# A selective-scan phase on one core: a second PSUM accumulator for the summed states, u*dt computed at the half where it is used, and the projections placed three scans apart

## The chip, the cores and the metric

The kernel runs on one core of one Trainium2 chip. The core has a matrix engine (TensorE, PE in the profile), a vector engine (VectorE, DVE), an activation engine (ScalarE, ACT), a general engine (GpSimd, POOL) and DMA queues. SBUF and PSUM are its two on-chip memories. Each engine works through its own instruction stream in program order, and engines wait for one another on semaphores. The metric is the device time of the whole program in microseconds (us).

## The reference

One adaLN block over `x` of 32 sequences, 256 tokens and 128 channels. Its first part is a state-space layer, and only that part is touched here:

```
h  = layernorm(x) * (1 + ca) + sa
xz = h @ Wi.T + bi ;  x_in, z = halves of xz            # 256 channels each
u  = silu(causal_conv4(x_in) + conv_b)
dt = softplus(x_in[..., :32] @ Wdt.T + bdt)
A  = -exp(A_log)                                         # (256, 16)
for each token t:                                        # h0 = 0
    h = h * exp(dt_t[:, :, None] * A) + dt_t[:, :, None] * Bm * u_t[:, :, None]
    y = sum over the 16 states of h * Cm
out = (y * silu(z)) @ Wo.T + bo + x * mean(Dv)
x   = x + ga * out
```

Behind it come a second normalisation, attention, a router and a mixture of 8 experts, which the change leaves as they are.

## The kernel before

`scan_phase` holds the state-space layer. The 8192 tokens are cut into 8 groups (`NG`) of `GR` = 1024 tokens, four sequences each. A tile is 128 channels by 1024 tokens. The 256 inner channels are two halves `h`, each with 16 states, so a group has 32 items (`ITEMS`); item `j` is state `j % 16` of half `j // 16`. The word slot below means the turn `j` of an engine's loop over the items of a group.

Every item passes three engines. ACT makes the decay `a = exp(A * dt)` into a ring of `A_RING` = 6 buffers (line 473); decay `j` waits until scan `j - 6` has read its buffer. DVE runs the recurrence over the 1024 tokens as one scan instruction into a ring of `G_RING` = 4 buffers (line 723); scan `j` waits for decay `j` and for the sum of item `j - 4`. PE multiplies the scan's result by a diagonal matrix of `Cm * Bm` and accumulates it over the 16 items of a half in PSUM (`yp`, line 345). An fp32 matmul of 512 columns stands in the trace as two passes, so one item is 4 passes. When a half is complete, DVE multiplies `yp` by the gate `z` (line 674, `gate`). There is one `yp`, so the first sum of the next half waits for the gate.

The scan's second operand is `w = u * dt` (line 685, `drive`), held in PSUM for both halves. A constant `BIG` is then added to `dt` at the first token of each sequence (`set_first`, line 582), which makes the decay there zero and so starts the sequence from an empty state. `w` must be made from `dt` without it, so `set_first` waits for `w`.

The work that feeds the next group is woven into the slots of this one. PE runs the projections ("fronts") `h` (a transpose), `x0`, `x1`, `dt0`, `dt1`, `z0`, `z1` and the output projection `out`, all through one PSUM tile `fp`: `PE_AT` gives the slot in which PE issues each, just ahead of that slot's sum, and `AHEAD` how many groups ahead it works. Each front waits until ACT has drained the one before out of `fp`; ACT does so `LAG` = 7 slots later. ACT also makes the taps of the convolution (`TAP_AT`; the first tap of a half writes `u`, which the last `w` of that half must have read), the softplus in two passes over both halves (`EXP_AT`, `LN_AT`) and three silus between two table loads (`SILU_AT`). POOL adds the taps, finishes the softplus, adds the skip and output terms (through a tile `mix`) and normalises two groups ahead (`centre`, `normalise`; it uses `mix` too).

```
decay j : wait(act, scanned, g * ITEMS + j - A_RING + 1)
scan j  : dve.wait_ge(decay_ready, g * ITEMS + j + 1) ; wait(dve, summed, g * ITEMS + j - G_RING + 1)
front   : wait(pe, drained, unit[k, g])          # every front before it is drained
tap 0   : wait(act, w_ready, 2 * g)              # both w of the group before are made
```

Of the kernel before, what the change touches and what calls it, by code (L numbers as in the profile page):

```python
# [19 lines left out]
ALU = mybir.AluOpType  # L20
# [3 lines left out]
P = 128  # L24
# [180 lines left out]
def scan_phase(nc, t, sb, ps, sems, E):  # L205

    ITEMS = 2 * NST
    GT = GR // P
    PE_AT = {"out": 3, "x0": 5, "x1": 7, "dt0": 10, "dt1": 12, "z0": 15, "z1": 18, "h": 21}
    FRONT = ("h", "x0", "x1", "dt0", "dt1", "z0", "z1")  # L210
    AHEAD = {"out": -1, "h": 2}
    LAG = A_RING + 1
    TAP_AT = {13: (0, 0), 14: (0, 1), 15: (0, 2), 16: (0, 3), 18: (1, 0), 19: (1, 1), 20: (1, 2), 21: (1, 3)}
    EXP_AT, LN_AT, SILU_AT = PE_AT["dt1"] + LAG + 1, PE_AT["z1"] + LAG, PE_AT["z1"] + LAG + 1
    ROOT_AT = 12
    HALF1_AT, HALF0_AT, NEXT_AT = 1, NST + 1, 27
# [14 lines left out]
    with ExitStack() as st:  # L231
# [26 lines left out]
        pmod = yp[:, 0:6 * S]  # L258
        pdv = yp[:, CH:CH + 1]
        (con_in, x_first, x_next, x_late, xT_early, xT_late, small_in, weights_in, weights_late) = sems(  # L260
            st, "con_in", "x_first", "x_next", "x_late", "xT_early", "xT_late", "small_in", "weights_in", "weights_late")
        (c_silu, a_exp, mod_made, dv_made, cb_ready, step, mod_ready, ga_ready, skip_ready, diag_ready) = sems(
# [36 lines left out]
        def _(pe):  # L299
# [76 lines left out]
        def _(act):  # L376
# [35 lines left out]
            def make_tap(h, k, g):  # L412
                act.wait_ge(drained, unit[f"x{h}", g] + 1)
                src = xin[h][:, :, k:k + B]
                w = E.col("conv_w", h * 4 + k)
                if k == 0:
                    wait(act, w_ready, 2 * g)
                    dst = u[:, h, :].rearrange("p (s b) -> p s b", s=GS)
                    i = nc.scalar.activation(dst, src, ACT.Identity, bias=E.col("conv_b", h), scale=w)
                else:  # L420
                    n = (g - 1) * 6 + h * 3 + k - 1
                    wait(act, tap_added, n - 1)
                    dst = tap[n % 2][:].rearrange("p (s b) -> p s b", s=GS)
                    i = nc.scalar.activation(dst, src, ACT.Identity, scale=w)  # L424
                i.then_inc(tap_ready, 1)
# [100 lines left out]
        def _(pool):  # L526
# [13 lines left out]
            def centre(g):  # L540
                x = E.bufH[:, g * GR:(g + 1) * GR].rearrange("p (n d) -> p n d", d=D)
                c = xn[:].rearrange("p (n d) -> p n d", d=D)
                if g == 2:
                    pool.wait_ge(x_late, 16)
                fold(mix[:, 0:GR // 2].rearrange("p (n d) -> p n d", d=D // 2), x[:, :, 0:D // 2], x[:, :, D // 2:D])
                halve(mix[:, 0:GR // 2].rearrange("p (n d) -> p n d", d=D // 2), D // 4)
                nc.gpsimd.tensor_scalar(mean[:], mix[:, 0:GR // 2].rearrange("p (n d) -> p n d", d=D // 2)[:, :, 0],
# [65 lines left out]
            set_first(0, 0)  # L613
            for g in range(NG):
                set_first(g, 1)
                if g + 2 < NG:
                    centre(g + 2)
                if g > 0:
                    add_mix(g - 1)
                if g + 2 < NG:  # L620
                    normalise(g + 2)
                pool.wait_ge(drained, unit["h", g] + 1)
                add_skip(g)
                if g + 1 < NG:
                    add_taps(g + 1)
                    add_soft(g + 1)
                    set_first(g + 1, 0)
            add_mix(NG - 1)

        @block.vector  # L630
        def _(dve):
# [38 lines left out]
            def gate(g, h):  # L670
                dve.wait_ge(summed, g * ITEMS + (h + 1) * NST)
                if g > 0:
                    dve.wait_ge(filled, unit["out", g - 1] + 1)
                nc.vector.tensor_tensor(yg[h][:], yp[:], z[(2 * g + h) % 3][:], ALU.mult).then_inc(gated, 1)  # L674

            def drive(g, h):
                if g > 0:
                    dve.wait_ge(dt_added, 2 * (g - 1) + h + 1)
                else:
                    dve.wait_ge(soft_ready, 1)  # L680
                    dh = dt[0][:, h, :]
                    nc.vector.tensor_tensor(dh, dh, soft[:, h, :], ALU.add).then_inc(soft0_added, 1)
                    dve.wait_ge(soft0_added, h + 1)
# [926 lines left out]
```

## Time and profile before

| | |
|---|---|
| time before | 1595.92 us, median of 3 runs (1595.73 to 1599.86) |
| the profiled execution | 1597.63 us, its span 1595.8 us |
| PE, DVE, ACT, POOL busy in the span | 77%, 66%, 53%, 48% |
| first scan, last scan | 55.0 us, 709.5 us |
| scans | 256, mean 2266 ns |
| sums | 1024 passes, mean 628 ns |

The profile is one execution. Its busy shares are means over the whole program, and the scan phase is a little over two fifths of it, so the timeline of that phase is what is to be read. A row of a timeline gives the start, the length, engine, line, operation, operands and count of a run of like instructions, and in brackets how long the engine had been idle and who released it. Records of neighbouring instructions on DVE and ACT overlap by some 0.1 us, so the distance from start to start is the cost of one in a row.

### The profile page before, as it was taken

To read this page: it belongs to the slowest core of one execution; us is meant where nothing else is said; L and a number is where in the kernel's file an instruction comes from. 1 tells how busy PE (TensorE), PEld (TensorE's weight loads), DVE (VectorE), ACT (ScalarE), POOL (GpSimd) and SP (SyncE) were. 2 spreads that over 40 slices of the span, in tenths; PEclk is the share of its full clock that TensorE was granted. 3 is DMA by queue.
4 is the path that set the end of the run, shared out by engine and by line. 5 is a ranking of instruction groups with operands and counts; after the bars stand their busy time and mean duration, and the time that the engine had idled before them with its cause. 6 is when DMAs were issued, how large, how long until landed. Compare 5 with 4: busy or idle time off the path is not lost. (4 is left out here: it accounts for less than half of the span.)

```text
span 1595.8 us, 22297 instructions
## 1 busy us (share of the span) xinstructions
PE 1226.9 (77%) x8384; PEld 709.0 (44%) x8384; DVE 1050.0 (66%) x1741; ACT 847.3 (53%) x1146; POOL 769.8 (48%) x654
## 2 busy tenths in 40 slices
PE   5698989898989999885568887744302999999943
PEld 2233333333333333334446555644201777767632
DVE  5789897979898999986836767667401334343323
ACT  3896969777786878526955655443101333322210
POOL 5353636262727333203222323047773788787880
PEclk8899999999998999996868999655555999999976
DMA  6000000000000000007500000001113455555437
GB/s 245 0 0 0 1 0 0 1 0 0 0 1 0 0 1 1 0 0 286 158 2 3 3 4 3 1 29 55 53 54 101 76 82 81 79 80 80 53 33 216
DMA packets 80461, 71.23 MB, mean 45 GB/s; under 512 B 7760, under 2 KB 70640, under 8 KB 79984
## 3 DMA queue, kind: packets, MB, share of 16 engines
q1 hardware_dynamic: 50928, 46.62, 9.6%
q0 software_dynamic: 27136, 19.15, 8.8%
q10 hardware_dynamic: 2304, 4.20, 0.7%
q8 instruction: 60, 0.98, 0.3%
q14 instruction: 33, 0.27, 0.1%
HBM read 28.99 MB, written 40.96 MB: 44 GB/s over the span
## 5 line engine op out<-in xcount | busy, mean ns | idle before, releaser
L723 DVE TENSOR_TENSOR_SCAN g<-a,w 128x1024 f32<-128x1024 f32 x256 | 563.5, 2266 | 47.3 <-PE yp L345 39.7
L345 PE MATMUL yp<-g,diag_cb 128*128 128x512 f32 x1024 | 493.0, 628 | 65.4 <-DVE yg L674 37.1
L345 PEld LDWEIGHTS yp<-g,diag_cb 128*128 128x128 f32 x1024 | 197.4, 200 | 350.2 <-issue 241.4
L473 ACT ACTIVATE a<-dt,A 128x1024 f32<-128x1024 f32 x256 | 287.5, 1144 | 109.4 <-DVE g L723 106.4
L1497 POOL DMA_INDIRECT sums<-eyo,etoken x160 | 249.0, 1556 | 46.2 <-issue 42.3
L1444 ACT ACTIVATE ehid<-e_pH 128x512 f32<-128x512 f32 x160 | 95.5, 597 | 211.6 <-PE e_pH L1426 211.6
L1309 POOL DMA_INDIRECT slots<-orows,oidx x128 | 123.1, 962 | 94.6 <-DVE oidx L1270 55.9
L1460 DVE TENSOR_SCALAR eyo<-e_pY,eweight 128x128 f32<-128x128 f32 x160 | 45.0, 344 | 186.9 <-DMA sums<-eyo,etoken 133.3
L1433 PEld LDWEIGHTS e_pY<-w,ehid 128*128 128x128 f32 x1280 | 149.1, 192 | 19.3 <-issue 18.6
L1426 PE MATMUL e_pH<-exT,w 128*128 128x512 f32 x320 | 147.1, 603 | 6.2 <-DVE exT L1452 6.2
L1433 PE MATMUL e_pY<-w,ehid 128*128 128x128 f32 x1280 | 149.5, 275 | 0.4 <-DVE eyo L1460 0.4
L571 POOL TENSOR_TENSOR u<-u,tap 128x1024 f32<-128x1024 f32 x42 | 99.1, 2359 | 52.5 <-ACT tap L424 49.2
L1020 POOL TENSOR_TENSOR sc<-sc,mx 128x1024 f32<-128x1024 f32 x32 | 60.5, 1912 | 128.7 <-DVE mx L1084 128.7
L582 POOL TENSOR_TENSOR dt<-dt,con 128x4 f32<-128x4 f32 x16 | 3.3, 203 | 204.0 <-DVE w L685 204.0
L1426 PEld LDWEIGHTS e_pH<-exT,w 128*128 128x128 f32 x320 | 58.5, 193 | 67.2 <-issue 66.8
L1418 PE MATMUL e_pX<-con,exr 128*128 128x128 f32 x160 | 25.0, 281 | 71.8 <-DMA exr<-slots 71.8
L1079 DVE STREAM_TRANSPOSE sc<-psL 128x2048 f32<-128x2048 f32 x16 | 37.1, 2317 | 64.6 <-PE psL L969 64.6
L325 PE MATMUL fp<-bufH,wi 128*128 128x512 f32 x128 | 67.2, 651 | 12.7 <-ACT mix L464 6.0
L1452 DVE COPY exT<-e_pX 128x512 f32<-128x512 f32 x40 | 27.4, 684 | 72.0 <-PE e_pX L1418 71.2
L589 POOL TENSOR_TENSOR bufX<-bufX,mix 128x1024 f32<-128x1024 f32 x8 | 18.9, 2362 | 88.8 <-ACT mix L464 88.8
L1029 ACT ACTIVATE kd<-psKV,con 128x256 f32<-128x256 f32 x64 | 25.1, 475 | 62.5 <-PE psKV L948 62.4
L577 POOL TENSOR_TENSOR dt<-dt,soft 128x1024 f32<-128x1024 f32 x14 | 32.8, 2366 | 50.0 <-ACT soft L443 50.0
(201 smaller groups left out, 1849.9 us busy)
## 6 DMA issues: line engine op xcount, KB each, us to landing
slots<-blank SPq DMA_DIRECT2D x20, 528.0 KB, 6.1
exr<-slots SPq DMA_DIRECT2D x40, 264.0 KB, 3.0
sums<-blank SPq DMA_DIRECT2D x13, 512.0 KB, 6.6
w<-in_w SPq DMA_DIRECT2D x16, 256.0 KB, 3.7
bufH<-sums SPq DMA_DIRECT2D x8, 512.0 KB, 7.1
out<-cfo ACTq DMA_DIRECT2D x16, 256.0 KB, 4.8
bufH<-in_x SPq DMA_DIRECT2D x1, 3072.0 KB, 14.6
bufX<-in_xT SPq DMA_DIRECT2D x1, 3072.0 KB, 21.9
```

The costliest lines, as they stand in the source:

```text
L325: i = nc.tensor.matmul(o, E.wi[:, m * P:(m + 1) * P], E.bufH[:, lo:lo + CH], start=True, stop=True)
L345: i = nc.tensor.matmul(yp[:, q * CH:(q + 1) * CH], E.diag_cb[:, h, n, :], g_[j % G_RING][:, q * CH:(q + 1) * CH], start=(n == 0), stop=(n ...
L473: nc.scalar.activation(a[j_ring(g, j)][:], dt[g % 2][:, h, :], ACT.Exp, scale=E.A[:, h, n:n + 1]).then_inc(decay_ready, 1)
L571: nc.gpsimd.tensor_tensor(u[:, h, :], u[:, h, :], tap[n % 2][:], ALU.add).then_inc(tap_added, 1)
L723: nc.vector.tensor_tensor_scan(g_[j % G_RING][:], a[j_ring(g, j)][:], w[:, h, :], 0.0, ALU.mult, ALU.add).then_inc(scanned, 1)
L1020: nc.gpsimd.tensor_tensor(x, x, mx[c % 2][:, at].unsqueeze(2).to_broadcast([P, HALF, S]), ALU.subtract).then_inc(shifted[h], 1)
L1309: pool.indirect_dma_start(t["slots"], bass.IndirectOffsetOnAxis(ap=idx[q % 2][:, k, j:j + 1], axis=0), rows[q % 2][:, j, :], None).then_in ...
L1426: nc.tensor.matmul(pH[:, f, :], w1[c.half()][:, f * P:(f + 1) * P], xT[c.par][:], start=True, stop=True).then_inc(hidden, 1)
L1433: i = nc.tensor.matmul(pY[c.par][:, j, :], hid[c.par][:, f, j * P:(j + 1) * P], w2[c.half()][:, f, :], start=(f == 0), stop=(f == 3))
L1444: nc.scalar.activation(hid[c.par][:, f, :], pH[:, f, :], ACT.Gelu).then_inc(active, 1)
L1460: i = nc.vector.tensor_scalar(yo[c.par][:, j, :], pY[c.par][:, j, :], weight[c.seat()][:, j:j + 1], None, ALU.mult)
L1497: pool.indirect_dma_start(t["sums"], bass.IndirectOffsetOnAxis(ap=token[c.seat()][:, j:j + 1], axis=0), yo[c.par][:, j, :], None, compute_ ...
```

## The change

Four things change, all in `scan_phase`.

1. `yp` becomes two tiles, one for each half, and `w` becomes one tile instead of one for each half.
2. `w` of a half is made right ahead of that half's first scan, at slots 0 and 16, instead of at slot 27 of the group before and slot 1. It is made in two instructions: the first tokens of the four sequences from a copy `lead` (POOL takes it before `BIG` is added), and the other 255 from `dt`. `w_ready` now counts two for each half, and the first tap of a half waits for the count of its own half.
3. The fronts stand at slots 4, 7, 9, 12, 15, 18, 21 and 24, `x0` and `x1` work two groups ahead, and the taps, softplus, silus and gates move with them.
4. POOL runs `centre` at the end of its turn, three groups ahead, and prepares `dt` for both halves at once.

```diff
-    PE_AT = {"out": 3, "x0": 5, "x1": 7, "dt0": 10, "dt1": 12, "z0": 15, "z1": 18, "h": 21}
+    PE_AT = {"out": 4, "h": 7, "dt0": 9, "dt1": 12, "z0": 15, "z1": 18, "x0": 21, "x1": 24}
-    AHEAD = {"out": -1, "h": 2}
+    AHEAD = {"out": -1, "h": 2, "x0": 2, "x1": 2}
-    TAP_AT = {13: (0, 0), 14: (0, 1), 15: (0, 2), 16: (0, 3), 18: (1, 0), 19: (1, 1), 20: (1, 2), 21: (1, 3)}
+    TAP_AT = {7: (0, 0), 8: (0, 1), 12: (0, 2), 13: (0, 3), 15: (1, 0), 16: (1, 1), 18: (1, 2), 19: (1, 3)}
-    HALF1_AT, HALF0_AT, NEXT_AT = 1, NST + 1, 27
+    HALF1_AT, HALF0_AT = 2, NST + 2
...
-        yp = ps(st, "yp", [P, GR])
-        w = ps(st, "w", [P, 2, GR])
+        yp = [ps(st, f"yp{i}", [P, GR]) for i in range(2)]
+        w = ps(st, "w", [P, GR])
...
-                    wait(pe, gated, 2 * g + h)
+                    wait(pe, gated, 2 * g + h - 1)
...
-            front("h", 1)
+            for k in ("h", "x0", "x1"):
+                front(k, 1)
...
-                    wait(act, w_ready, 2 * g)
+                    wait(act, w_ready, 4 * (g - 1) + 2 * h + 2)
...
             drain_h(1)
+            drain_x(0, 1)
+            drain_x(1, 1)
...
             def set_first(g, h):
-                pool.wait_ge(w_ready, 2 * g + h + 1)
+                if g > 0:
+                    pool.wait_ge(dt_added, 2 * (g - 1) + h + 1)
...
+                nc.gpsimd.tensor_copy(lead[g % 2][:, h], first).then_inc(lead_kept, 1)
...
             def drive(g, h):
...
+                dve.wait_ge(dt_set, 2 * g + h + 1)
                 dve.wait_ge(silu_ready, 3 * g + 1)
-                nc.vector.tensor_tensor(w[:, h, :], u[:, h, :], dt[g % 2][:, h, :], ALU.mult).then_inc(w_ready, 1)
+                wait(dve, scanned, g * ITEMS + h * NST)
...
+                nc.vector.tensor_tensor(wv[:, :, 0:1], uv[:, :, 0:1], lead[g % 2][:, h], ALU.mult).then_inc(w_ready, 1)
+                nc.vector.tensor_tensor(wv[:, :, 1:B], uv[:, :, 1:B], dv[:, :, 1:B], ALU.mult).then_inc(w_ready, 1)
...
                     if j % NST == 0:
-                        dve.wait_ge(w_ready, 2 * g + h + 1)
+                        drive(g, h)
+                        dve.wait_ge(w_ready, 2 * (2 * g + h + 1))
```

First place: ACT around the half of a middle group. Before, from the decay of slot 16 to the first tap of the second half (`xin1` is the second half of the projected input, `dt0` and `soft` take the two parts of the softplus of the next group out of `fp`).

```order
L473 ACTIVATE a4<-dt1,A 128x1024 [waits scanned,dt_set]
L424 ACTIVATE tap0<-xin0,cols 128x1024 [waits tap_added,drained]
L473 ACTIVATE a5<-dt1,A 128x1024 [waits scanned]
L434 ACTIVATE dt0<-fp,cols 128x1024 [waits dt_added,filled]
L435 ACTIVATE soft<-fp,cols 128x1024
L473 ACTIVATE a0<-dt1,A 128x1024 [waits scanned]
L419 ACTIVATE u<-xin1,cols 128x1024 [waits w_ready,drained]
```

Now, from the decay of slot 14 to that of slot 17.

```order
L476 ACTIVATE a2<-dt1,A 128x1024 [waits scanned]
L394 ACTIVATE bufH<-fp,mod 128x256 [waits filled]
L394 ACTIVATE bufH<-fp,mod 128x256 x3
L476 ACTIVATE a3<-dt1,A 128x1024 [waits scanned]
L422 ACTIVATE u<-xin1,cols 128x1024 [waits w_ready,drained]
L476 ACTIVATE a4<-dt1,A 128x1024 [waits scanned,dt_set]
L437 ACTIVATE dt0<-fp,cols 128x1024 [waits dt_added,filled]
L438 ACTIVATE soft<-fp,cols 128x1024
L427 ACTIVATE tap1<-xin1,cols 128x1024 [waits tap_added,drained]
L476 ACTIVATE a5<-dt1,A 128x1024 [waits scanned]
```

The decay with the wait for `dt_set` is the one of slot 16, the second half's first. The first tap of the second half stood two slots behind it and now stands one slot ahead of it, with its wait for `w_ready`, and the drain of `dt0` now comes behind that tap.

Second place: PE in the first half of a middle group (`yp0` is the first half's accumulator). Before, from the sum of slot 8 to that of slot 12.

```order
L345 MATMUL yp<-g0,diag_cb 128x512 x2
L345 MATMUL yp<-g1,diag_cb 128x512 x2
L321 MATMUL fp<-xin0,wdt 128x512 x2
L345 MATMUL yp<-g2,diag_cb 128x512 x2
L345 MATMUL yp<-g3,diag_cb 128x512 x2
L321 MATMUL fp<-xin0,wdt 128x512 x2
L345 MATMUL yp<-g0,diag_cb 128x512 x2
```

Now, the same slots.

```order
L347 MATMUL yp0<-g0,diag_cb 128x512 x2
L323 MATMUL fp<-xin0,wdt 128x512 x2
L347 MATMUL yp0<-g1,diag_cb 128x512 x2
L347 MATMUL yp0<-g2,diag_cb 128x512 x2
L347 MATMUL yp0<-g3,diag_cb 128x512 x2
L323 MATMUL fp<-xin0,wdt 128x512 x2
L347 MATMUL yp0<-g0,diag_cb 128x512 x2
```

`dt1` is the second of the two projections in each piece. It stays at slot 12, ahead of the sum of slot 12 (buffer `g0`), and `dt0` moves from slot 10 to slot 9.

Third place: DVE at the half. Before, from the scan of slot 15 to that of slot 18.

```order
L723 SCALAR_TENSOR_TENSOR g3<-a3,w 128x1024 [waits summed,decay_ready]
L723 SCALAR_TENSOR_TENSOR g0<-a4,w 128x1024 [waits summed,decay_ready,w_ready]
L723 SCALAR_TENSOR_TENSOR g1<-a5,w 128x1024 [waits summed,decay_ready]
L674 TENSOR_TENSOR yg0<-yp,z2 128x1024 [waits filled,summed]
L723 SCALAR_TENSOR_TENSOR g2<-a0,w 128x1024 [waits summed,decay_ready]
```

Now.

```order
L742 SCALAR_TENSOR_TENSOR g3<-a5,w 128x1024 [waits summed,decay_ready]
L701 TENSOR_TENSOR w<-u,lead1 128x4 [waits scanned,silu_ready,dt_set]
L702 TENSOR_TENSOR w<-u,dt1 128x4x255
L742 SCALAR_TENSOR_TENSOR g0<-a0,w 128x1024 [waits summed,decay_ready,w_ready]
L742 SCALAR_TENSOR_TENSOR g1<-a1,w 128x1024 [waits summed,decay_ready]
L742 SCALAR_TENSOR_TENSOR g2<-a2,w 128x1024 [waits summed,decay_ready]
L689 TENSOR_TENSOR yg0<-yp0,z2 128x1024 [waits filled,summed]
```

The two instructions that make `w` now stand between the scans of slots 15 and 16, and the gate one scan later.

## Rows read from the trace of the kernel before

**Rows 1.** The page: span.
```profile
span 1595.8 us, 22297 instructions
```
**Rows 2.** Groups of instructions by line, scan phase: busy, mean ns, idle before.
```profile
L723 DVE TENSOR_TENSOR_SCAN g<-a,w 128x1024 f32<-128x1024 f32 x256 | 563.5, 2266 | 47.3 <-PE yp L345 39.7 <-ACT a L473 7.4
L345 PE MATMUL yp<-g,diag_cb 128*128 128x512 f32 x1024 | 493.0, 628 | 65.4 <-DVE yg L674 37.1 <-DVE g L723 27.9
...
L674 DVE TENSOR_TENSOR yg<-yp,z 128x1024 f32<-128x1024 f32 x16 | 19.4, 1211 | 19.3 <-PE yp L345 19.3
...
L464 ACT ACTIVATE mix<-fp,skip,mod 128x256 f32<-128x256 f32 x32 | 15.4, 562 | 47.5 <-POOL var L558 25.2 <-PE fp L334 22.3
```
**Rows 3.** Timeline of DVE in one group, from its slot 1 to its slot 17.
```profile
309.47 1.20 DVE L674 TENSOR_TENSOR yg<-yp,z 128x1024 f32<-128x1024 f32 x1
310.58 1.23 DVE L685 TENSOR_TENSOR w<-u,dt 128x1024 f32<-128x1024 f32 x1
...
332.06 4.46 DVE L723 TENSOR_TENSOR_SCAN g<-a,w 128x1024 f32<-128x1024 f32 x2 [4.77 <-PE yp L345]
...
356.81 1.23 DVE L674 TENSOR_TENSOR yg<-yp,z 128x1024 f32<-128x1024 f32 x1 [2.30 <-PE yp L345]
```
**Rows 4.** Timeline of DVE: first and last w at slot 27, an unbroken stretch.
```profile
54.95 4.46 DVE L723 TENSOR_TENSOR_SCAN g<-a,w 128x1024 f32<-128x1024 f32 x2 [4.94 <-ACT a L473]
...
125.37 1.21 DVE L685 TENSOR_TENSOR w<-u,dt 128x1024 f32<-128x1024 f32 x1
...
628.30 1.21 DVE L685 TENSOR_TENSOR w<-u,dt 128x1024 f32<-128x1024 f32 x1
...
681.22 30.59 DVE L723 TENSOR_TENSOR_SCAN g<-a,w 128x1024 f32<-128x1024 f32 x14
```
**Rows 5.** Timeline of PE in the same group.
```profile
310.72 6.86 PE L345 MATMUL yp<-g,diag_cb 128*128 128x512 f32 x12 [3.49 <-DVE yg L674]
...
326.56 3.08 PE L325 MATMUL fp<-bufH,wi 128*128 128x512 f32 x4 [2.12 <-ACT mix L464]
...
346.01 1.98 PE L321 MATMUL fp<-xin,wdt 32*128 32x512 f32 x4
347.92 5.42 PE L345 MATMUL yp<-g,diag_cb 128*128 128x512 f32 x12
```
**Rows 6.** Timeline of ACT in the same group.
```profile
344.74 1.10 ACT L435 ACTIVATE soft<-fp,cols 128x1024 f32<-128x1024 f32 x1
345.74 1.14 ACT L473 ACTIVATE a<-dt,A 128x1024 f32<-128x1024 f32 x1
346.77 1.23 ACT L419 ACTIVATE u<-xin,cols 128x1024 f32<-128x1024 f32 x1
347.91 1.14 ACT L473 ACTIVATE a<-dt,A 128x1024 f32<-128x1024 f32 x1
```
**Rows 7.** Timeline of PE at the start, to the first sums.
```profile
37.73 3.38 PE L325 MATMUL fp<-bufH,wi 128*128 128x512 f32 x4 [2.21 <-ACT soft L435]
42.32 1.98 PE L325 MATMUL fp<-bufH,wi 128*128 128x512 f32 x4 [1.20 <-ACT z L410]
...
57.38 5.50 PE L345 MATMUL yp<-g,diag_cb 128*128 128x512 f32 x8 [10.78 <-DVE g L723]
```
**Rows 8.** Stretch at the first sums: busy of PE, PEld, DVE, ACT, POOL, then PE clock.
```profile
54.00:58.00 4.00, 0.62 (x1) 0.50 (x2) 3.05 (x2) 4.00 (x5) 0.00 (x0) 0.50 0.00 0
```
**Rows 9.** One line of DVE: ns least, median, most.
```profile
L703 DVE TENSOR_TENSOR g<-g,mod x2: 193/254/315, 14.6 to 16.0; 128x32 f32<-128x32 f32 x2
```
**Rows 10.** Timeline of ACT in that group: first and last of the silu block's instructions.
```profile
367.60 1.28 ACT L451 ACT_TABLE_LOAD   x1
...
372.72 1.28 ACT L455 ACT_TABLE_LOAD   x1
```
**Rows 11.** Timeline of ACT at the start, to the first decays.
```profile
51.88 1.93 ACT L391 ACTIVATE bufH<-fp,mod 128x256 f32<-128x256 f32 x4
53.69 8.42 ACT L473 ACTIVATE a<-dt,A 128x1024 f32<-128x1024 f32 x8
```

More of the change, by code:

```diff
@@ L208, in scan_phase @@
     GT = GR // P
-    PE_AT = {"out": 3, "x0": 5, "x1": 7, "dt0": 10, "dt1": 12, "z0": 15, "z1": 18, "h": 21}
+    PE_AT = {"out": 4, "h": 7, "dt0": 9, "dt1": 12, "z0": 15, "z1": 18, "x0": 21, "x1": 24}
     FRONT = ("h", "x0", "x1", "dt0", "dt1", "z0", "z1")
-    AHEAD = {"out": -1, "h": 2}
+    AHEAD = {"out": -1, "h": 2, "x0": 2, "x1": 2}
     LAG = A_RING + 1
-    TAP_AT = {13: (0, 0), 14: (0, 1), 15: (0, 2), 16: (0, 3), 18: (1, 0), 19: (1, 1), 20: (1, 2), 21: (1, 3)}
-    EXP_AT, LN_AT, SILU_AT = PE_AT["dt1"] + LAG + 1, PE_AT["z1"] + LAG, PE_AT["z1"] + LAG + 1
-    ROOT_AT = 12
-    HALF1_AT, HALF0_AT, NEXT_AT = 1, NST + 1, 27
+    TAP_AT = {7: (0, 0), 8: (0, 1), 12: (0, 2), 13: (0, 3), 15: (1, 0), 16: (1, 1), 18: (1, 2), 19: (1, 3)}
+    EXP_AT, LN_AT, SILU_AT = PE_AT["dt1"] + LAG + 1, PE_AT["dt1"] + LAG + 3, PE_AT["z1"] + LAG + 1
+    ROOT_AT = 3
+    HALF1_AT, HALF0_AT = 2, NST + 2
     EXP_LN = "natural_log_exp_and_others"
     unit, n_units = {}, 0
-    for k, g in [(k, 0) for k in FRONT] + [("h", 1)]:
+    for k, g in [(k, 0) for k in FRONT] + [("h", 1), ("x0", 1), ("x1", 1)]:
         unit[k, g] = n_units
@@ L248, in scan_phase @@
         dvm = sb(st, "dvm", [P, 1])
+        lead = [sb(st, f"lead{i}", [P, 2, GS, 1]) for i in range(2)]
         cut, parts = 0, {}
@@ L255, in scan_phase @@
         fp = ps(st, "fp", [P, GR])
-        yp = ps(st, "yp", [P, GR])
-        w = ps(st, "w", [P, 2, GR])
-        pmod = yp[:, 0:6 * S]
-        pdv = yp[:, CH:CH + 1]
+        yp = [ps(st, f"yp{i}", [P, GR]) for i in range(2)]
+        w = ps(st, "w", [P, GR])
+        pmod = yp[0][:, 0:6 * S]
+        pdv = yp[0][:, CH:CH + 1]
         (con_in, x_first, x_next, x_late, xT_early, xT_late, small_in, weights_in, weights_late) = sems(
@@ L272, in scan_phase @@
             "sk_made", "x1_ready")
+        (lead_kept,) = sems(st, "lead_kept")
         small = [(ct, "ct"), (wmod.rearrange("p (k d) -> p k d", k=6), "wmod"), (E.cols[:], "cols"),
@@ L344, in sum_states @@
                 for q in range(2):
-                    i = nc.tensor.matmul(yp[:, q * CH:(q + 1) * CH], E.diag_cb[:, h, n, :],
+                    i = nc.tensor.matmul(yp[h][:, q * CH:(q + 1) * CH], E.diag_cb[:, h, n, :],
                                          g_[j % G_RING][:, q * CH:(q + 1) * CH], start=(n == 0), stop=(n == NST - 1))
@@ L544, in centre @@
                     pool.wait_ge(x_late, 16)
+                else:
+                    pool.wait_ge(x1_ready, 2 * g - 5)
                 fold(mix[:, 0:GR // 2].rearrange("p (n d) -> p n d", d=D // 2), x[:, :, 0:D // 2], x[:, :, D // 2:D])
@@ L579, in set_first @@
             def set_first(g, h):
-                pool.wait_ge(w_ready, 2 * g + h + 1)
+                if g > 0:
+                    pool.wait_ge(dt_added, 2 * (g - 1) + h + 1)
+                else:
+                    pool.wait_ge(soft0_added, h + 1)
                 first = dt[g % 2][:, h, :].rearrange("p (s b) -> p s b", s=GS)[:, :, 0:1]
+                wait(pool, w_ready, 4 * (g - 2) + 2 * h + 2)
+                nc.gpsimd.tensor_copy(lead[g % 2][:, h], first).then_inc(lead_kept, 1)
+                pool.wait_ge(lead_kept, 2 * g + h + 1)
                 nc.gpsimd.tensor_tensor(first, first, E.const("big").unsqueeze(1).to_broadcast([P, GS, 1]),
@@ L613, in _ @@
             set_first(0, 0)
+            set_first(0, 1)
+            centre(2)
             for g in range(NG):
-                set_first(g, 1)
                 if g + 2 < NG:
-                    centre(g + 2)
+                    normalise(g + 2)
                 if g > 0:
                     add_mix(g - 1)
[L620 to L623, printed above, removed]
                 if g + 1 < NG:
@@ L627, in _ @@
                     set_first(g + 1, 0)
+                    set_first(g + 1, 1)
+                pool.wait_ge(drained, unit["h", g] + 1)
+                add_skip(g)
+                if g + 3 < NG:
+                    centre(g + 3)
             add_mix(NG - 1)
@@ L673, in gate, with add_first_soft @@
                     dve.wait_ge(filled, unit["out", g - 1] + 1)
-                nc.vector.tensor_tensor(yg[h][:], yp[:], z[(2 * g + h) % 3][:], ALU.mult).then_inc(gated, 1)
-            def drive(g, h):
[L677 to L683, printed above, removed]
+                nc.vector.tensor_tensor(yg[h][:], yp[h][:], z[(2 * g + h) % 3][:], ALU.mult).then_inc(gated, 1)
+            def add_first_soft(h):
+                dve.wait_ge(soft_ready, 1)
+                dh = dt[0][:, h, :]
+                nc.vector.tensor_tensor(dh, dh, soft[:, h, :], ALU.add).then_inc(soft0_added, 1)
+            def drive(g, h):
+                dve.wait_ge(dt_set, 2 * g + h + 1)
                 dve.wait_ge(silu_ready, 3 * g + 1)
-                nc.vector.tensor_tensor(w[:, h, :], u[:, h, :], dt[g % 2][:, h, :], ALU.mult).then_inc(w_ready, 1)
+                wait(dve, scanned, g * ITEMS + h * NST)
+                wv, uv, dv = [x.rearrange("p (s b) -> p s b", s=GS) for x in (w[:], u[:, h, :], dt[g % 2][:, h, :])]
+                nc.vector.tensor_tensor(wv[:, :, 0:1], uv[:, :, 0:1], lead[g % 2][:, h], ALU.mult).then_inc(w_ready, 1)
+                nc.vector.tensor_tensor(wv[:, :, 1:B], uv[:, :, 1:B], dv[:, :, 1:B], ALU.mult).then_inc(w_ready, 1)
             dve.wait_ge(x_first, 16)
@@ L714, in _ @@
             normalise(1)
-            drive(0, 0)
+            add_first_soft(0)
+            add_first_soft(1)
             for g in range(NG):
@@ L727, in _ @@
                             gate(g - 1, 1)
-                        drive(g, 1)
                     if j == HALF0_AT:
                         gate(g, 0)
-                    if j == NEXT_AT and g + 1 < NG:
-                        drive(g + 1, 0)
             gate(NG - 1, 1)
```

2 lines of the change are left out of this document (1 added, 1 removed).

## The prediction

> **What bounds the kernel now.** I read the page first, then the groups by line, then the timelines of DVE, PE and ACT over one middle group, and last the start. In the groups by line DVE's 256 scans are the largest item; DVE stood idle 47.3 us before them, 39.7 of it for PE's sums, and 19.3 us before the gates, also for PE [rows 2]. So DVE is the bound and PE ends its waits. Fourteen scans in a row take 30.59 us [rows 4]; without the tail of the last record, (30.59 - 0.08) / 14 = 2.18 us each. A gate costs 310.58 - 309.47 = 1.11 us and a w 1.1 us or so, from start to start [rows 3]. A group is 32 scans, 2 gates and 2 w: 69.8 + 2.2 + 2.2 = 74.2 us of DVE. Six groups, from slot 27 to slot 27, take 628.30 - 125.37 = 502.93 us [rows 4], 83.8 each, so 9.6 us of each are waits.
>
> The timelines tell where. PE cannot begin the second half's sums until the gate has read `yp`: it idled 3.49 us, and at the other gate DVE idled 2.30 us [rows 3, 5]. The fronts stand close between slots 3 and 18, and PE, with a front every two or three sums, runs out of the four buffers' slack: DVE once idled 4.77 us [rows 3]. ACT's drain of `out` waited 25.2 us in all for POOL's use of `mix` [rows 2], and PE's next front behind it 2.12 us [rows 5]. PE's clock pays too: 4 passes, 1.98 us at the full clock, took 3.08 after that wait [rows 5] and 3.38 after one of 2.21 at the start [rows 7].
>
> **What the change removes.** With two accumulators PE need not wait for the gate. Fronts three slots apart need 3 sums and a front, 16 passes of at most 5.42 / 12 = 0.45 us [rows 5], so 7.2 us against 3 scans of 6.5; over six fronts PE falls 4 us behind, which the ring of four (8.7 us) covers. `centre` at the end of POOL's turn frees `mix` before ACT needs it. I let all 9.6 us a group go.
>
> **What it adds on DVE.** Each w now stands between two scans that it depends on: the two records no longer overlap (0.08), each of two waits on DVE's own semaphore costs some 0.03, the record is 1.23 us [rows 3], and there is a small instruction of 4 columns. The nearest row for that, 32 columns, is 193 to 315 ns [rows 9]; I take 0.19, the least, since it is the smaller, and as bounds 0 and 0.315. That is 1.5 us a w, and 69.8 + 2.2 + 3.0 = 75.0 us a group. The Trainium skill (Perfetto Trace Analysis, Optimizing Scalar/DVE Operations) gives about 60 ns as the overhead of a DVE instruction on SBUF; by it the 14 or so small instructions would come to 1 us in place of 3.
>
> **What it adds between the engines.** Here is the term that decides. The first tap of the second half writes `u` and must wait for `w_ready` of its own half, 4g + 4, which DVE reaches only after scan 15. But ACT has the tap in slot 15, ahead of decay 16, and ACT runs up to six items ahead: it gets there about when DVE is at scan 10. It stands there while DVE goes through scans 10 to 15 and makes w. Queued behind the tap on ACT are decay 16 and the drain of `dt0`. Waiting for that drain is PE's front `dt1` at slot 12, and behind it, in program order, the sum of slot 12; and scan 16 needs the sum of slot 12. So the ring of four is used up when DVE arrives. From the end of scan 15:
>
> - w ready at 1.45;
> - ACT, after 0.1: the tap 1.14 (347.91 - 346.77), decay 1.03, relu 1.00 (as from the abs to its next), abs 1.10 [rows 6], so `fp` is free at 5.8;
> - PE, idle since about 10 us, does `dt1` and the sum, 8 passes. After an idle of 10.78 us eight passes took 5.50 us [rows 7], at a granted clock of 0.50 of full, which is 1.2 GHz [rows 8]. So 5.9 + 5.5 = 11.4.
>
> Scan 16 starts at 11.45 and DVE has stood idle 10.0 us. The bounds: all eight passes at the full clock, 2 x 1.98 less an overlap of 0.2, 3.7 us, stall 8.2; all at half, 2 x 3.38 = 6.8, stall 11.3.
>
> Two small ones follow. The gate of slot 18 finds the sum of slot 15 just made: 0.3 us. And ACT, without its lead, has from 5.8 us on 12 decays of 1.04 to 1.1, 3 taps, 3 more drains (`dt1` twice 1.0, `z0`, `z1`), exp and ln (1.8 and 1.9), and the silu block of 374.0 - 367.6 = 6.4 us [rows 10] before it drains `x0` in slot 28: 31 us, so at 37.0. PE then does `x1` and the sum of slot 24 (3.7 us), to 40.7, while DVE after 12 scans and a gate would be at scan 28 at 39.0. That is 1.5 us, taken as it comes; bounds 0 and twice that.
>
> So a group is 75.0 + 10.0 + 0.3 + 1.5 = 86.8 us, against 83.8.
>
> **The start.** `x0` and `x1` of group 1 are now projected and drained before the first decay. Drain of `h` ends at 53.8 [rows 11]; PE, idle 7 us by then, takes 3.38 for `x0`, ACT 1.1, PE 1.98 for `x1` after its wait of about 1.2 (the pair in rows 7 is the same pattern), ACT 1.0: the first decay starts near 61.7, not at 53.69 [rows 11]. That is 8.0 us; bounds 6.5 (both at full clock) and 9.5 (both at half).
>
> **The sum.** Six group lengths: 6 x 86.8 - 502.9 = +17.9. From the first scan to the first slot 27: 70.4 us before [rows 4]; now 28 scans 61.0, a w 1.5, a gate 1.1 and the stall 10.3 = 73.9: +3.5. After the last w of slot 27 nothing stalls (the last group feeds none), but the dearer w: +0.3. The start +8.0. Together +29.7. The rest of the program is the same instructions. The profiled execution's span of 1595.8 us [rows 1] becomes 1625.5, its own time 1597.6 becomes 1627.3; against the runs' median of 1595.92 I say **1625.6 us**.
>
> **The rivals.**
> - *The hold in slot 15 costs nothing* (the side that ends faster). If something makes ACT arrive there late, or the wait is met early, the 7 x 10.3 + 6 x 1.5 = 81.1 us fall away and 29.7 becomes -51.4: 1544.5 us. For it speaks that the same tap waited for nothing before [rows 6]; against it, that its count then was of the group before, and w is now made behind scan 15. It decides from where the group's stalls come below 11.8 - 29.7 / 7 = 7.6 us; the least I can make of them is 8.2. Chance 0.10.
> - *The clock stays up* through PE's wait, so each half costs 8.2: 7 x 1.8 less, and the 9 us of the second wait shrink to nothing as PE is less late: 1625.6 - 12.6 - 9 = 1604. Against it stands the row of 5.50 us. Chance 0.12.
> - *The second accumulator buys nothing*: after the hold PE is four sums late at half clock, and the gate of slot 18 waits for its sums as long as now, 2.30 us [rows 3], in each group, with the stall at its upper bound: +14 and +9, 1649 us. Beside this, the Trainium skill (TensorE: Matmul & The Clock Gate, HAM oscillation) tells of a matmul kernel whose PSUM double-buffering gave no further gain once its waits had been dealt with. Chance 0.13.
> - *No net effect*, the two sides cancelling within 5 us: 0.03.
> - The forecast itself, 1612 to 1636: 0.62.
>
> **How the numbers follow.** A change of under 0.3% (4.8 us) can't be told from none. Slower is the forecast, the slow rival and most of the warm-clock one: 0.85. Faster 0.11, the same 0.04. The range takes in the upper part of the warm-clock case and the lower part of the slow one: 1607 to 1642; inside it about 8 in 10.
>
> **What would show it.** In the profile after: DVE's idle before the scans over 70 us, most of it for PE's sums, in one wait of 8 to 11 us a group right behind w of slot 16; ACT idle 10 us or more before the first tap of the second half, released by w; PE idle about 10 us before `dt1`, released by ACT's abs, with clock 0.5 after it; no wait of PE for a gate; no wait of ACT for POOL's `var`; the first scan near 63. Wrong I am if ACT's tap in slot 15 stands no longer than before, if PE's `dt1` starts without that idle, or if group lengths fall to 76.

## The result and the profile after

The changed kernel takes 1658.66 us, median of 4 runs (1657.8 to 1660.64), against 1595.83 for the kernel before: 1.0388 times as long (95% interval 1.0372 to 1.0405), 62.8 us more. I had forecast slower by 29.7 us, 1607 to 1642. The direction held, the size did not, and the time lies outside the range.

The page and the groups by line of the scan phase, after (compare [rows 1, 2]):

```profile
span 1656.5 us, 22341 instructions
```
```profile
L742 DVE TENSOR_TENSOR_SCAN g<-a,w 128x1024 f32<-128x1024 f32 x256 | 562.8, 2266 | 116.8 <-PE yp L347 103.8 <-ACT a L476 12.7
L347 PE MATMUL yp<-g,diag_cb 128*128 128x512 f32 x1024 | 500.9, 639 | 30.9 <-DVE g L742 29.9
...
L323 PE MATMUL fp<-xin,wdt 32*128 32x512 f32 x64 | 49.2, 907 | 74.7 <-ACT soft L438 65.5 <-ACT bufH L394 7.9 <-ACT xin L406 1.2
...
L689 DVE TENSOR_TENSOR yg<-yp,z 128x1024 f32<-128x1024 f32 x16 | 19.4, 1212 | 6.4 <-PE yp L347 6.4
...
L422 ACT ACTIVATE u<-xin,cols 128x1024 f32<-128x1024 f32 x14 | 17.3, 1234 | 95.3 <-DVE w L702 95.3
...
L467 ACT ACTIVATE mix<-fp,skip,mod 128x256 f32<-128x256 f32 x32 | 15.4, 562 | 19.0 <-PE fp L336 19.0
```

DVE's wait for sums went from 39.7 to 103.8 us. What the change was to remove is gone: PE waits for no gate (37.1 before), ACT's drain of `out` for no `var` (25.2 before). In their place ACT waits 95.3 us for w ahead of the first tap of the second half, and PE 65.5 us for the drain of `dt0`.

The timeline of DVE over one middle group, start, length, and idle before in brackets:

```profile
423.08 0.17 DVE L701 TENSOR_TENSOR w<-u,lead 128x4 f32<-128x4 f32 x1
...
432.09 21.88 DVE L742 TENSOR_TENSOR_SCAN g<-a,w 128x1024 f32<-128x1024 f32 x10
456.96 2.29 DVE L742 TENSOR_TENSOR_SCAN g<-a,w 128x1024 f32<-128x1024 f32 x1 [2.99 <-PE yp L347]
459.78 4.46 DVE L742 TENSOR_TENSOR_SCAN g<-a,w 128x1024 f32<-128x1024 f32 x2 [0.54 <-PE yp L347]
464.38 0.17 DVE L701 TENSOR_TENSOR w<-u,lead 128x4 f32<-128x4 f32 x1
464.46 1.22 DVE L702 TENSOR_TENSOR w<-u,dt 128x1020 f32<-128x1020 f32 x1
477.73 2.29 DVE L742 TENSOR_TENSOR_SCAN g<-a,w 128x1024 f32<-128x1024 f32 x1 [12.05 <-PE yp L347]
...
485.48 1.23 DVE L689 TENSOR_TENSOR yg<-yp,z 128x1024 f32<-128x1024 f32 x1 [0.62 <-PE yp L347]
486.62 28.45 DVE L742 TENSOR_TENSOR_SCAN g<-a,w 128x1024 f32<-128x1024 f32 x13
515.21 0.17 DVE L701 TENSOR_TENSOR w<-u,lead 128x4 f32<-128x4 f32 x1
```

A group, w to w, is 515.21 - 423.08 = 92.1 us; I had said 86.8, and before it was 83.8 [rows 4]. There are two larger waits: 12.05 us at scan 16, and one that I had not forecast, 2.99 + 0.54 us at scans 13 and 14. The wait at scan 16 is 12.05 us in each of the seven groups that feed another. The last group, which feeds none, has no wait ahead of a scan:

```profile
695.96 0.17 DVE L701 TENSOR_TENSOR w<-u,lead 128x4 f32<-128x4 f32 x1
...
742.53 28.41 DVE L742 TENSOR_TENSOR_SCAN g<-a,w 128x1024 f32<-128x1024 f32 x13
```

The same half of the middle group on ACT and on PE:

```profile
450.55 1.15 ACT L476 ACTIVATE a<-dt,A 128x1024 f32<-128x1024 f32 x1
465.78 1.24 ACT L422 ACTIVATE u<-xin,cols 128x1024 f32<-128x1024 f32 x1 [14.08 <-DVE w L702]
466.93 1.13 ACT L476 ACTIVATE a<-dt,A 128x1024 f32<-128x1024 f32 x1
467.97 1.09 ACT L437 ACTIVATE dt<-fp,cols 128x1024 f32<-128x1024 f32 x1
468.96 1.09 ACT L438 ACTIVATE soft<-fp,cols 128x1024 f32<-128x1024 f32 x1
```
```profile
450.72 2.42 PE L323 MATMUL fp<-xin,wdt 32*128 32x512 f32 x4 [1.42 <-ACT bufH L394]
453.07 8.32 PE L347 MATMUL yp<-g,diag_cb 128*128 128x512 f32 x12
470.11 3.77 PE L323 MATMUL fp<-xin,wdt 32*128 32x512 f32 x4 [8.72 <-ACT soft L438]
473.82 8.19 PE L347 MATMUL yp<-g,diag_cb 128*128 128x512 f32 x12
```

The chain is the one forecast: ACT stands 14.08 us at the tap, then tap, decay, relu, abs, then PE's `dt1` and the sum of slot 12. But PE needs 477.7 - 470.1 = 7.6 us for those eight passes, where I took 5.5. And at 453.07 twelve passes take 8.32 us, where twelve at the full clock took 5.42 [rows 5], right behind a wait of 1.42 us for the drain of `h`. The stretches, in order busy of PE, PEld, DVE, ACT and POOL, then the granted clock:

```profile
424.00:450.00 26.00, 22.83 (x57) 9.43 (x55) 25.96 (x14) 17.45 (x21) 7.83 (x4) 1.00 0.00 0
452.00:458.00 6.00, 6.00 (x8) 2.19 (x7) 3.01 (x2) 0.00 (x0) 0.00 (x0) 0.51 0.00 0
466.00:478.00 12.00, 7.89 (x9) 3.01 (x10) 0.27 (x1) 12.00 (x12) 4.69 (x2) 0.50 0.00 0
```

Both stretches run at half the full clock, 1.2 GHz. The Trainium skill (TensorE: Matmul & The Clock Gate, The HAM clock gate) names half and full rate as the gate's two states; the trace agrees, with 0.50 and 1.00 wherever a stretch lies inside one level. The last but one group has no `h` front; its PE passes `dt0` without a wait, and DVE has no wait at its scan 13. In the first group PE waits 0.87 us at `dt0`, the clock stands at 0.50 from 87 to 90 us only, and DVE does not wait there either.

The start, on ACT and on DVE:

```profile
50.32 1.93 ACT L394 ACTIVATE bufH<-fp,mod 128x256 f32<-128x256 f32 x4
...
60.33 4.25 ACT L476 ACTIVATE a<-dt,A 128x1024 f32<-128x1024 f32 x4
```
```profile
61.56 34.95 DVE L742 TENSOR_TENSOR_SCAN g<-a,w 128x1024 f32<-128x1024 f32 x16 [12.67 <-ACT a L476]
```

### The profile page after: what moved, and what is told of

It reads as the page before. It is cut to its first block and busy times, and to the rows that moved or that the text cites. A ratio compares the mean times of both kernels' runs of the same rounds, so it can differ in the third digit from the quotient of the medians.

```text
span 1656.5 us, 22341 instructions
## 1 busy us (share of the span) xinstructions
PE 1251.9 (76%) x8384; PEld 718.3 (43%) x8384; DVE 1053.2 (64%) x1757; ACT 847.4 (51%) x1146; POOL 776.2 (47%) x670
## 5 line engine op out<-in xcount | busy, mean ns | idle before, releaser
L742 DVE TENSOR_TENSOR_SCAN g<-a,w 128x1024 f32<-128x1024 f32 x256 | 562.8, 2266 | 116.8 <-PE yp L347 103.8
L347 PE MATMUL yp<-g,diag_cb 128*128 128x512 f32 x1024 | 500.9, 639 | 30.9 <-DVE g L742 29.9
L347 PEld LDWEIGHTS yp<-g,diag_cb 128*128 128x128 f32 x1024 | 202.4, 204 | 327.0 <-issue 266.3
L323 PE MATMUL fp<-xin,wdt 32*128 32x512 f32 x64 | 49.2, 907 | 74.7 <-ACT soft L438 65.5
L1095 DVE STREAM_TRANSPOSE sc<-psL 128x2048 f32<-128x2048 f32 x16 | 37.1, 2317 | 64.3 <-PE psL L985 64.3
L422 ACT ACTIVATE u<-xin,cols 128x1024 f32<-128x1024 f32 x14 | 17.3, 1234 | 95.3 <-DVE w L702 95.3
L323 PEld LDWEIGHTS fp<-xin,wdt 32*128 32x128 f32 x64 | 14.7, 253 | 100.1 <-ACT soft L438 72.1
```

Of the source, the lines that this page charges most:

```text
L323: i = nc.tensor.matmul(o, E.wdt[:, h * P:(h + 1) * P], xin[0][0:DTR, 2 * n:2 * n + 2, DCONV - 1:PADB], start=True, stop=True)
L347: i = nc.tensor.matmul(yp[h][:, q * CH:(q + 1) * CH], E.diag_cb[:, h, n, :], g_[j % G_RING][:, q * CH:(q + 1) * CH], start=(n == 0), stop= ...
```

## The experiments

Kernels sent together share their runs of the kernel before, whose median was 1599.7 us beside the first four, 1597.4 beside the next four and 1599.1 beside the last two. Ratios are to these, with 95% intervals. A difference in us is one within such a set; a comparison across sets, with the changed kernel too, is one of ratios. Waits are from one profile of each.

**First set: what holds the group.** I call the stand of ACT at the tap in slot 15, with what it costs DVE at scan 16, the hold.

*Side tile.* The first tap of the second half goes to a tile of its own:

```diff
-                    wait(act, w_ready, 4 * (g - 1) + 2 * h + 2)
-                    dst = u[:, h, :].rearrange("p (s b) -> p s b", s=GS)
+                    wait(act, w_ready, 4 * (g - 1) + 2)
+                    dst = (yg[1][:] if h else u[:, 0, :]).rearrange("p (s b) -> p s b", s=GS)
...
-                        nc.gpsimd.tensor_tensor(u[:, h, :], u[:, h, :], tap[n % 2][:], ALU.add).then_inc(tap_added, 1)
+                        if h == 1 and k == 1:
+                            pool.wait_ge(w_ready, 4 * g)
+                        old = yg[1][:] if h == 1 and k == 1 else u[:, h, :]
+                        nc.gpsimd.tensor_tensor(u[:, h, :], old, tap[n % 2][:], ALU.add).then_inc(tap_added, 1)
```

> The first tap of the second half is written to yg1, which lies idle then, and GpSimd's first addition of that half reads it from there and writes u; so GpSimd waits for w of the second half, and ScalarE no longer does. Nothing else moves. If ScalarE's hold in slot 15 is the cause of VectorE's 12.05 us wait ahead of scan 16, 7 of them go: 1658.7 - 84 = 1574 us. If the 3.4 us wait at scan 13 of the first half is an aftermath of the hold as well, another 17 us go and the time is 1557. Rival: the 12 us come from TensorE's own load in the first half (fronts at slots 9 and 12), then the time stays above 1640.

1586.06 us, ratio 0.9916 (0.9891 to 0.9941), 0.8% below the kernel before. All the waits at scan 16 are gone, and GpSimd waits for w in ACT's place:

```profile
L581 POOL TENSOR_TENSOR u<-yg,tap 128x1024 f32<-128x1024 f32 x7 | 16.4, 2348 | 89.5 <-DVE w L705 89.5
```

So the hold is what the 12 us came from. The time lies above both numbers, since DVE still waits 36.2 us for sums, 11.6 at scan 13 of five groups and 24.6 at scan 28 of six:

```profile
341.10 6.64 DVE L745 TENSOR_TENSOR_SCAN g<-a,w 128x1024 f32<-128x1024 f32 x3 [2.34 <-PE yp L347]
...
380.89 8.82 DVE L745 TENSOR_TENSOR_SCAN g<-a,w 128x1024 f32<-128x1024 f32 x4 [4.30 <-PE yp L347]
```

The first is left of the 3.5 us, so about two thirds of that wait are no aftermath of the hold. The second is the wait at scan 28 that I had forecast for the changed kernel at 1.5 us and that does not occur there: while DVE stands 12 us at scan 16, ACT catches up, and that hides it. On PE it is a wait at `x1` for the drain of `x0`, with the clock at 0.67 from 376 to 380 us:

```profile
375.59 3.49 PE L327 MATMUL fp<-bufH,wi 128*128 128x512 f32 x4 [2.67 <-ACT xin L406]
```

*Side tile and `dt0` in slot 10:*

```diff
-    PE_AT = {"out": 4, "h": 7, "dt0": 9, "dt1": 12, "z0": 15, "z1": 18, "x0": 21, "x1": 24}
+    PE_AT = {"out": 4, "h": 7, "dt0": 10, "dt1": 12, "z0": 15, "z1": 18, "x0": 21, "x1": 24}
```

> The side tile as in the run before it, and dt0 in slot 10 in place of 9, so that it stands three slots behind h, and ScalarE has drained h when TensorE comes to it. If the wait of 1.4 us for that drain is what lets the granted clock fall to 1.2 GHz in the first half, the clock stays at 2.4 GHz there and the wait at scan 13 is gone: 17 us less than the side tile alone if it still has it, the same time if it has not. Rival: the clock falls because of the gaps around the gate in slots 0 to 4; then moving dt0 changes nothing.

1570.44 us, 0.9825 (0.9798 to 0.9851): 15.6 less than the side tile alone. That is near the 17, but only in part by the way forecast:

```profile
L745 DVE TENSOR_TENSOR_SCAN g<-a,w 128x1024 f32<-128x1024 f32 x256 | 561.4, 2263 | 32.0 <-PE yp L347 18.5 <-ACT a L476 13.0
```

No wait at scan 13 is left, which was 11.6 us and not 17 with the side tile. The waits at scan 28 fell as well, from 24.6 to 11.9 us, and 1.2 to 1.8 us came new at scan 16 in four groups, behind a wait of PE for the drain of `dt0`.

*Late taps*, with the silus two slots later:

```diff
-    TAP_AT = {7: (0, 0), 8: (0, 1), 12: (0, 2), 13: (0, 3), 15: (1, 0), 16: (1, 1), 18: (1, 2), 19: (1, 3)}
+    TAP_AT = {7: (0, 0), 8: (0, 1), 12: (0, 2), 13: (0, 3), 21: (1, 0), 22: (1, 1), 23: (1, 2), 24: (1, 3)}
-    EXP_AT, LN_AT, SILU_AT = PE_AT["dt1"] + LAG + 1, PE_AT["dt1"] + LAG + 3, PE_AT["z1"] + LAG + 1
+    EXP_AT, LN_AT, SILU_AT = PE_AT["dt1"] + LAG + 1, PE_AT["dt1"] + LAG + 3, PE_AT["z1"] + LAG + 3
```

> No side tile: the four taps of the second half stand in slots 21 to 24 in place of 15 to 19, and the silus in slot 28 in place of 26. ScalarE then comes to the first of them when VectorE is at scan 16 or so, and waits under 2 us. If the hold is the cause, as with the side tile: 1557 to 1575 us. If instead the crowding of ScalarE's work behind slot 20 matters, VectorE waits for decays in slots 26 to 31, 3 to 6 us a group, and it comes out at 1580 to 1615.

1565.29 us, 0.9794 (0.9766 to 0.9822): a table of slots alone undoes the hold. DVE waits 11.0 us in all for sums, at scan 13 of five groups, and does not wait for crowded decays.

*Fillers for PE ahead of `dt1`:*

```diff
+                                if k == "dt1":
+                                    for r in range(10):
+                                        nc.tensor.matmul(yp[1][:, (r % 2) * CH:(r % 2 + 1) * CH], E.ident,
+                                                         E.diag_cb[:, 0, 0:4, :], start=True, stop=True)
                                 front(k, of)
```

> The changed kernel with its hold, and ten more matmuls of 512 columns (20 passes) in slot 12 ahead of TensorE's wait for the drain of dt0, into the other accumulator, whose content is thrown away. They take 8.6 us of the 8.7 to 10.7 that TensorE stands idle there. If the part of the stall that I put at 5.5 us and that measures 7.6 is long because the clock has fallen to 1.2 GHz, the eight passes take 3.7 us, the stall falls from 12.05 to about 8.2, and 7 x 3.9 = 27 us go: 1632. Rival: the clock is not what makes them slow, or the fillers delay dt1: 1658 or more.

1644.54 us, 1.0302 (1.0261 to 1.0342). The wait at scan 16 is 8.46 us in five groups and 10.1 in two:

```profile
373.94 1.98 PE L323 MATMUL fp<-xin,wdt 32*128 32x512 f32 x4 [0.59 <-ACT soft L442]
375.85 5.42 PE L347 MATMUL yp<-g,diag_cb 128*128 128x512 f32 x12
```
```profile
370.00:380.00 10.00, 9.40 (x22) 3.79 (x21) 2.03 (x1) 10.00 (x11) 4.23 (x2) 1.00 0.00 0
```
```profile
377.97 6.64 DVE L746 TENSOR_TENSOR_SCAN g<-a,w 128x1024 f32<-128x1024 f32 x3 [8.46 <-PE yp L347]
...
410.27 8.82 DVE L746 TENSOR_TENSOR_SCAN g<-a,w 128x1024 f32<-128x1024 f32 x4 [4.55 <-PE yp L347]
```

So 3.6 us of the 12.05 are the clock, whose share I had mis-sized. In the two groups with 10.1 us PE still waited 2.1 us behind the fillers and the clock fell again. Only about half of the 27 us came out as time, 0.9% by the ratios: with a shorter hold the wait at scan 28 comes back, 1.3 to 4.6 us in six groups.

**Second set: the waits that are left, and the parts.**

*Side tile, `dt0` in slot 10, and the silus later:*

```diff
-    EXP_AT, LN_AT, SILU_AT = PE_AT["dt1"] + LAG + 1, PE_AT["dt1"] + LAG + 3, PE_AT["z1"] + LAG + 1
+    EXP_AT, LN_AT, SILU_AT = PE_AT["dt1"] + LAG + 1, PE_AT["dt1"] + LAG + 3, PE_AT["z1"] + LAG + 4
```

> The side tile and dt0 in slot 10, and the silus in slot 29 in place of 26, behind the drain of x0. In the run without this VectorE waits 4.2 us a group at scan 28, behind TensorE, which waits 2.4 us at x1 for the drain of x0 and then runs at 1.2 GHz. If the silu block of 6.4 us ahead of that drain is the cause, the wait goes: 6 x 4 = 24 us less, 1546. Rival: the wait only moves to the next front or to the gate of the group, then less than 8 us go.

1562.21 us, 0.9778 (0.9761 to 0.9795). The wait at scan 28 is gone in every group, so the silu block ahead of the drain of `x0` was its cause; 4.5 us of waits for sums remain. The gain over the side tile with `dt0` in slot 10 is 0.5%, some 7 us and not 24: there the wait was 4 us in two groups and 0.8 in four, 12 in all, so the expectation had taken its largest for its mean.

*Late taps and `dt0` in slot 10*, both edits as above:

> The late taps (slots 21 to 24, silus 28) and dt0 in slot 10. With the late taps alone VectorE still waits 0.8 to 3.5 us at scan 13 in each group. If this wait comes from TensorE's 1.4 us for the drain of h ahead of dt0 and from the clock behind it, some 10 to 15 us go: 1550 to 1555. Rival: now dt1 comes two slots behind dt0 and waits instead, as it does 1.45 us with the side tile; then under 5 us go.

1549.55 us, 0.9704 (0.9681 to 0.9728). No scan waits for a sum:

```profile
L742 DVE TENSOR_TENSOR_SCAN g<-a,w 128x1024 f32<-128x1024 f32 x256 | 560.7, 2263 | 13.2 <-ACT a L476 12.7
```

Against the late taps alone 0.9% less, about 14 us, as expected; the rival's wait at `dt1` does not show.

*One accumulator*, on top of that:

```diff
-        yp = [ps(st, f"yp{i}", [P, GR]) for i in range(2)]
+        yp = [ps(st, "yp", [P, GR])] * 2
-                    wait(pe, gated, 2 * g + h - 1)
+                    wait(pe, gated, 2 * g + h)
-    HALF1_AT, HALF0_AT = 2, NST + 2
+    HALF1_AT, HALF0_AT = 1, NST + 1
```

> As the run before it in this list, but with one accumulator for both halves, the first sum of a half waiting for the gate, and the gates in slots 1 and 17 as in the kernel before. It prices the second accumulator. If it is worth what the waits at the gates were before (DVE 19.3 us in all, and the 2 to 3 us a group that TensorE's 3.5 us and its clock cost it later), this run is 25 to 45 us slower than the one with two. Rival, that the second accumulator buys nothing: the same within 5 us.

1569.53 us, 0.9825 (0.9808 to 0.9842): 20.0 us slower than with two accumulators. PE waits for gates again:

```profile
L347 PE MATMUL yp<-g,diag_cb 128*128 128x512 f32 x1024 | 474.3, 614 | 56.1 <-DVE yg L689 48.9 <-DVE g L742 7.1
```

The second accumulator, with the gates one slot later that it allows, is worth 20 us once nothing else holds the group, less than the 25 I had as the least, and not nothing. The Trainium skill (TensorE: Matmul & The Clock Gate, HAM oscillation) tells of a kernel where PSUM double-buffering gave no further gain; here the runs show a gain, in a kernel in which the reader of the bank stands between two scans of the engine that bounds it.

*The drains of the start moved*, on top of late taps and `dt0` in slot 10:

```diff
-            drain_x(0, 1)
-            drain_x(1, 1)
...
                     decay(g, j)
+                    if g == 0 and j in (1, 4):
+                        drain_x(j // 4, 1)
```

> The late taps and dt0 in slot 10, and the drains of x0 and x1 of group 1 taken out of the start and put behind decays 1 and 4 of group 0. The first scan comes at the time of the kernel before, 55, and not at 61.6. If the start's 6.6 us are a loss of their own, 5 to 6.6 us go. Rival: TensorE's sum 0 now stands behind x1, and VectorE waits at scan 4 instead; then under 3 us go.

1544.84 us, 0.9666 (0.9645 to 0.9687), the fastest of all: 3.3% less than the kernel before and 4.7 us less than without it, a little under the 5 to 6.6 expected, and the two intervals overlap. The first scan starts at 55.17. In the profiles the last gate comes 7.5 us earlier (657.74 against 665.21), but what follows it, which the edit does not touch, takes 4.3 us longer in this one execution (885.8 against 881.5). DVE's whole wait ahead of scans is 5.8 us, 5.3 of it for decays at the start:

```profile
L742 DVE TENSOR_TENSOR_SCAN g<-a,w 128x1024 f32<-128x1024 f32 x256 | 560.8, 2263 | 5.8 <-ACT a L476 5.3
```
```profile
50.00:660.00 610.00, 572.07 (x1298) 237.79 (x1299) 599.05 (x303) 491.19 (x487) 279.76 (x240) 0.98 0.00 0
```

DVE is busy 599 of 610 us; the phase can't be much shorter without less work for it.

**Third set: single moves with the hold left in.**

*The changed kernel with `dt0` in slot 10:*

> The changed kernel with its hold, and dt0 in slot 10 in place of 9, nothing else. Two terms move against each other. The wait at scan 13 of the first half (3.4 us in five groups) goes if it is TensorE's wait for the drain of h and the clock behind it: -17. And ScalarE now drains dt0 in slot 17, so that one more tap and one more decay (1.04 each) stand between the end of the hold and that drain, in seven groups: +15. Together 1656 us, with VectorE's wait ahead of scan 16 at 14.1 us in place of 12.05. Rival: the wait at scan 13 stays, because it is an aftermath of the hold; then 1673.

1653.09 us, 1.0345 (1.0306 to 1.0384).

```profile
291.66 6.64 DVE L742 TENSOR_TENSOR_SCAN g<-a,w 128x1024 f32<-128x1024 f32 x3 [14.13 <-PE yp L347]
```

The wait at scan 16 is 14.13 us in four groups and 13.7 to 13.9 in three. The one at scan 13 is gone in every group, with the hold still there, so it came from `dt0` two slots behind `h`. The time is 3 us from the expected one, within its interval. The two instructions put ahead of the drain, 1.04 us each, lengthen the hold by their own length, 14.13 - 12.05 = 2.08.

*The changed kernel with the drains of the start moved*, as above:

> The changed kernel with its hold, and only the drains of x0 and x1 of group 1 moved from the start behind decays 1 and 4 of group 0. If the start is a loss of its own, it is worth as much here as beside the late taps: the first scan at 55 and 5 to 6.6 us less, 1653. Rival: in this kernel the hold of group 0 takes it back, since what ends the hold is a chain of its own, and under 2 us go.

1649.07 us, 1.0305 (1.0263 to 1.0348). The first scan starts at 55.23 and not at 61.56, so the start is a loss of its own. The ratio is 0.8% below the changed kernel's, 13 us, and the two intervals lie 0.2% apart, so how much of it beyond the 6.3 us between the first scans is real stays open.

## Why the prediction was wrong

By its own steps:

- **The bound, and what is removed.** DVE bounds, PE's waits for gates and ACT's wait for `var` are gone, as forecast, and the second accumulator is worth 20 us (one against two).
- **"I let all 9.6 us a group go."** This step failed. I had priced PE's fronts by their spacing of three slots and the ring of four, and left out that `h` and `dt0` stand two apart. ACT drains `h` behind decay 14, as PE comes to `dt0`: a wait of 1.42 us, behind it about eight passes at 1.2 GHz, and 3.4 to 3.5 us of DVE at scans 13 and 14 in five groups, 17.5 us in the profile. Moving `dt0` by one slot took this wait away in every run, with the hold and without it. The forecast had nothing for it. How the 3.5 us divide between PE's wait itself and the clock behind it, no run separates; where PE waited 1.45 us at `dt1` and the clock stayed at 1.00 (side tile, `dt0` in slot 10), DVE lost at most 1.8.
- **The hold.** The chain was right in each link: the tap, 14.08 us of ACT, the drain of `dt0`, `dt1`, the sum of slot 12. The side tile and the late taps remove it. Its size was 12.05 and not 10.0, 7 x 2.05 = 14 us. The term that failed is PE's 8 passes: 7.6 in place of 5.5 us. I had taken it from the row at the start [rows 7], after an idle of 10.78 us; that is one sample of how soon the clock rises, and here it rose only after the eighth pass in each group. The wait lies above my upper bound of 11.3 too: for four passes at half clock I had taken 3.38 us [rows 7], and they took 3.77. The fillers, with the clock at 1.00, brought the wait to 8.46; my lower bound was 8.2.
- **After the hold.** Scan 17 and the gate wait 0.6 to 1.1 us in place of 0.3, 4 us more in all. The wait at scan 28, 1.5 forecast, is 0 in this kernel, so 9 us less. DVE comes there some 3 us later than forecast (2.05 for the hold and about 1 for scan 17, the gate and the scan behind each), which is more than the 1.5.
- **w.** 75.0 us of DVE a group, as forecast: from the last group's w to the end of its scans, 695.96 to 770.94. The sum is right partly by luck. The small instruction takes 0.17 us as a record and 0.08 from start to start, 0.11 less than I took, but the gaps around w, where DVE waits on itself, are 0.13 and 0.04 us in place of 0.03 each, 0.11 more. The Trainium skill (Perfetto Trace Analysis, Optimizing Scalar/DVE Operations) gives about 60 ns of overhead for DVE on SBUF and about 125 on PSUM, where `w` lies; the 0.08 measured stands between them, and both are nearer to it than my row of 32 columns.
- **The start.** From the drain of `h` to the first decay ACT goes 60.33 - 50.32 = 10.0 us, before 1.8 [rows 11]: 8.2 us more, near the 8.0 forecast. The first scan comes only 6.6 us later, since the drain of `h` itself stood 1.6 us earlier in this execution. With the same start it stands between 50.3 and 55.5 us in the other profiles, so one profile does not tell the first scan's time to 1 us.

Summed: 17.5 + 14 + 4 - 9 - 1 = 25.5 of the 33 us that the forecast was short. Of the rest about 2 us lie behind the scan phase and 2 between the profiled execution and the median. Another 2 are the overlap of records, which each of the 22 small waits takes from DVE: the scan at 456.96 and the next start 2.82 us apart, which is 2.28 without the wait of 0.54, in place of 2.18. The last 1.5 I can't place.

The rival on the other side, 1544.5 us if the hold costs nothing, still had the start's 8.0 us in it. Its like is the run with late taps and `dt0` in slot 10, at 1549.55; that the run at 1544.84, with the start's drains moved too, meets the number is chance. The range was too narrow since its upper end let the clock and the gate be late, but no wait in the first half.

## What to carry to other kernels

A semaphore wait is placed by where the waiting engine is, not by the slot number: an engine that runs k items ahead meets it k items early, and everything queued behind it (here a drain that a projection needs, ahead of a sum) stands too. When two engines share one buffer through a lag, check each neighbouring pair of the schedule, not its mean spacing: one pair two slots apart cost VectorE 17.5 us of waits here. Price what TensorE does behind a wait at both clock levels, and let the range hold the slower one in each repetition.

## What the runs showed of the hardware

- Behind idles of 8.7 to 10.7 us eight passes took 7.6 us in all seven groups of the changed kernel, but behind one of 10.78 us in the kernel before 5.50 [rows 7]: the idle ahead does not by itself say how long the low clock lasts.
- A wait of 1.42 us at `dt0` was followed by half clock in the changed kernel, and so was one of 0.87 us in its first group. Waits of 1.32 and 0.81 us (at 434.42 and 426.85 us), in a stretch at 1.00, were not, nor was one of 1.45 us at `dt1` with the side tile and `dt0` in slot 10 (1.00 from 331 to 345 us). The length of the wait does not by itself say whether the clock falls, and no run here tells what does.
- A wait removed came back elsewhere twice: fillers and side tile both brought forth the wait at scan 28, which the hold had hidden.
